# Output projection in token rows, with later loads held back at the start, in a four-layer kernel on eight cores

## What was changed

The projection now takes the attended values as the stationary operand and W_o as the moving one, so y comes out in token rows; alpha is read from rows of `nat_a`, spread over the partitions by a DMA from DRAM; the transposes back (`b_turn_back`) are gone. For that the alpha, f_alpha and bias rows are made in layer 0 instead of during attention, and stored by the sync queue. At the start the sync queue waits until the first block has landed, then issues quarter 1 of the up weights, X of block 0 and the rest. The first up products do the two products with high activations of both tiles before those with low ones. Sequence b = 6 gets its piece of the hyper-network at its own turn.

```diff
...
 
-N_FA, N_BIAS = range(2)
-NAT = 2 * NB
+N_FA, N_BIAS, N_AA = range(3)
+NAT = 3 * NB
 C_NORM, C_AG, C_AB, C_AA, C_FG, C_FB, C_FA, C_LIN = range(8)
...
             "ring_pad", [("ring", [P, SLOTS, PIECE], F32)], [("wd", [P, NB, D], F32), ("wu", [P, NB, D], F32)])
-        (wa_hi, wa_lo), (km1, q1, o0, o1, hy_more, nat), (base_in,) = shared(
+        (wa_hi, wa_lo), (km1, q1, o0, o1, hy_more, nat, nat_a), (base_in,) = shared(
             "up_pad",
...
             [("km1", [P, 2, DC * BS, L], F32), ("q1", [P, DC * BS, 2, L], F32)]
-            + [(n, [P, DC, BT], F32) for n in ("o0", "o1")] + [("hy_more", [P, 2, 2, 512], F32), ("nat", [P, TILES, 2, D], F32)],
+            + [(n, [P, DC, BT], F32) for n in ("o0", "o1")] + [("hy_more", [P, 2, 2, 512], F32), ("nat", [P, TILES, 2, D], F32), ("nat_a", [P, TILES, D], F32)],
             [("base_in", [P, 4, D], F32)])
...
         recip_done, on_made, proj_done = sem("b_recip_done"), sem("b_on_made"), sem("b_proj_done")
-        b_yt_made, b_y_turned, b_resid_done = sem("b_yt_made"), sem("b_y_turned"), sem("b_resid_done")
+        b_yt_made, b_resid_done = sem("b_yt_made"), sem("b_resid_done")
 
...
             sem("nat_" + n) for n in ("cols_made", "turned", "rows_made", "st", "ld"))
-        base_made = sem("base_made")
+        nat_a_ld, base_made = sem("nat_a_ld"), sem("base_made")
         c_bias_made, c_scaled, c_resid_done = sem("c_bias_made"), sem("c_scaled"), sem("c_resid_done")
...
                 sp.dma_start(x_t1[:, :, :], x_turned_1).then_inc(xt1_ld, 16)
+                sp.wait_ge(first_ld, 16)
+                load_up(1)
                 load_x(0)
-                for q in range(1, QUARTERS):
+                for q in range(2, QUARTERS):
                     load_up(q)
...
                 load_ffn(1)
+                sp.wait_ge(nat_rows_made, 1)
+                sp.dma_start(nat_dram, nat_rows[0:NAT, :]).then_inc(nat_st, 16)
                 load_hyper(6)
...
                     load_hyper(2 * i + 4)
+                    if i == 2:
+                        sp.wait_ge(nat_st, 16)
+                        for s in range(2):
+                            rows = nat_dram[(4 + s) * TILES:(5 + s) * TILES].rearrange("r d -> (r d)")
+                            sp.dma_start(nat_a[s * L:(s + 1) * L].rearrange("p t d -> p (t d)"),
+                                         rows.unsqueeze(0).to_broadcast([L, TILES * D])).then_inc(nat_a_ld, 16)
                     load_hyper(2 * i + 5)
...
                 sp.dma_start(base_in[:, :, :], w_base).then_inc(base_ld, 16)
-                sp.wait_ge(nat_st, 16)
                 for s in range(2):
...
                     def columns(kind, c):
-                        return nat_cols[:, c].rearrange("p (s t k) -> p k t s", s=2, t=TILES)[:, kind]
+                        if kind == N_AA:
+                            return nat_cols[:, c, 2 * NB:].rearrange("p (s t) -> p t s", s=2)
+                        return nat_cols[:, c, 0:2 * NB].rearrange("p (s t k) -> p k t s", s=2, t=TILES)[:, kind]
 
...
                         pool.tensor_copy(columns(N_FA, c), by_tile(C_FA, c)).then_inc(cols_made, 1)
+                        pool.tensor_copy(columns(N_AA, c), by_tile(C_AA, c)).then_inc(cols_made, 1)
                         pool.tensor_scalar(columns(N_BIAS, c), by_tile(C_FA, c), out_b[:, c:c + 1], None, ALU.mult).then_inc(cols_made, 1)
...
                 pool.memset(v_bd[:, :, :, :, :].rearrange("p a b c d -> p (a b c d)"), 0.0).then_inc(v_zero, 1)
+                natural_columns()
                 rsqrt_b(0)
                 rsqrt_b(1)
-                natural_columns()
 
...
                 squares(1, sq_made)
+                act.wait_ge(nat_turned, 1)
+                act.activation(nat_rows[0:NAT, :], bank_t[0:NAT, 0:D], ACT.Identity).then_inc(nat_rows_made, 1)
                 gelu_of(2, 3)
...
                         turned_out(b - 1)
-                    if b == 7:
-                        hyper_out(HYPER_AT_B[6])
                     exponent(b)
...
                         values_out(1)
-                    if b not in (0, 6):
+                    if b > 0:
                         hyper_out(HYPER_AT_B[b])
-                    if b == 2:
-                        act.wait_ge(nat_turned, 1)
-                        act.activation(nat_rows[0:NAT, :], bank_t[0:NAT, 0:D], ACT.Identity).then_inc(nat_rows_made, 1)
-                        act.wait_ge(nat_rows_made, 1)
-                        act.dma_start(nat_dram, nat_rows[0:NAT, :]).then_inc(nat_st, 16)
                     if b < 6:
...
                     dve.wait_ge(proj_done, g + 1)
-                    wait(dve, b_y_turned, g)
-                    dve.tensor_tensor(y_t[:, :, :].rearrange("p c (b l) -> p c b l", l=L),
-                                      bank_g[:, :].rearrange("p (c b l) -> p c b l", c=DC, l=L),
-                                      CT[:, C_AA, :, g * BS:(g + 1) * BS].unsqueeze(3).to_broadcast([P, DC, BS, L]),
+                    if g == 0:
+                        dve.wait_ge(nat_a_ld, 2 * 16)
+                    else:
+                        dve.wait_ge(b_resid_done, g)
+                    dve.tensor_tensor(y_t[:, :, :], bank_g[:, :].rearrange("p (i d) -> p i d", d=D), nat_a[:, 2 * g:2 * g + 2],
                                       ALU.mult).then_inc(b_yt_made, 1)
...
                     xs = X[:, 2 * g:2 * g + 2]
-                    dve.wait_ge(b_y_turned, g + 1)
-                    dve.tensor_tensor(xs, bank_t[:, :].rearrange("p (i d) -> p i d", d=D), xs, ALU.add).then_inc(b_resid_done, 1)
+                    dve.wait_ge(b_yt_made, g + 1)
+                    dve.tensor_tensor(xs, xs, y_t[:, :, :], ALU.add).then_inc(b_resid_done, 1)
 
...
                 for b in range(NB):
-                    if b == 7:
-                        b_residual(0)
-                        last_squares(0)
                     shift(b)
...
                         b_scale(0)
+                        b_residual(0)
+                        last_squares(0)
                     if b in (3, 5):
...
                     if T == 0:
-                        dve.wait_ge(b_y_turned, BLOCKS)
+                        dve.wait_ge(b_resid_done, BLOCKS)
                         dve.wait_ge(nat_ld, 2 * 16)
...
                         pe.matmul(a_u[t][:, :], a_hi[:, t, 0], lo[0], start=False, stop=False)
+                    for t in range(2):
                         pe.wait_ge((a_lo_dve, a_lo_pool)[t], 1)
...
 
-                def turn_back():
-                    for i in range(2):
-                        for c in range(DC):
-                            ins = pe.transpose(bank_t[:, i * D + c * P:i * D + (c + 1) * P], y_t[:, c, i * P:(i + 1) * P], ident[:, :])
-                    return ins
-
                 def project(g, which):
...
                         pe.wait_ge(n_hg_made, 1)
+                    else:
+                        pe.wait_ge(nat_rows_made, 1)
                     turn_block(g).then_inc(n_turned, 1)
...
                         pe.wait_ge(b_yt_made, 1)
-                    for o in range(DC):
+                    for i in range(2):
                         for c in range(DC):
-                            ins = pe.matmul(bank_g[:, o * BT:(o + 1) * BT], wb[:, 3, c, o * P:(o + 1) * P],
-                                            attended[g][:, c], start=(c == 0), stop=(c == DC - 1))
+                            ins = pe.matmul(bank_g[:, i * D:(i + 1) * D], attended[g][:, c, i * P:(i + 1) * P], wb[:, 3, c],
+                                            start=(c == 0), stop=(c == DC - 1))
                     ins.then_inc(proj_done, 1)
 
-                def b_turn_back(g):
-                    pe.wait_ge(b_yt_made, g + 1)
-                    if g == 0:
-                        pe.wait_ge(nat_rows_made, 1)
-                    else:
-                        pe.wait_ge(n_hg_made, BLOCKS + 1)
-                    turn_back().then_inc(b_y_turned, 1)
-
                 def natural_turn():
-                    pe.wait_ge(cols_made, 2 * DC)
-                    pe.wait_ge(n_hg_made, BLOCKS)
+                    pe.wait_ge(cols_made, 3 * DC)
+                    pe.wait_ge(a_h_made, DC * TILES)
                     for c in range(DC):
...
                     pe.wait_ge(n_xn_made, 2 * (norm_index("C", g) + 1))
-                    pe.wait_ge(b_resid_done, g + 1)
+                    pe.wait_ge(n_hg_made, BLOCKS + g)
                     turn_block(g).then_inc(n_turned, 1)
...
                 a_down(1)
+                natural_turn()
                 up(2, 3)
...
                     score(b)
-                    if b == 7:
-                        b_turn_back(0)
                     if b == 0:
...
                         turn_probs(b - 1)
-                    if b == 7:
-                        hyper(HYPER_AT_B[6])
                     if b == 2:
...
                         b_out(0)
-                    if b not in (0, 6):
+                    if b > 0:
```

(3 more changed lines are left out.)

## The program it belongs to

```python
# x: (64, 64, 256) f32, cond: (64, 64) f32
def layer0(x, cond):                     # gated feed-forward with quantised activations
    scale = cond @ norm_w.T + 1.0
    h = x * (scale[:, None, :] * rsqrt(mean(x * x, -1) + 1e-6))
    val, gate = split(h @ up_w.T, 2, -1)             # 256 -> 2 x 1024
    h = val * gelu(gate)
    return act_quant(h) @ weight_quant(down_w).T + x
def layer1(x, t):                        # attention (16 heads of 16), then SwiGLU
    a_alpha = (t @ attn_alpha_w.T)[:, None, :]
    x = x + a_alpha * attention(ada_rmsnorm(x, t, attn_gamma_w, attn_beta_w), W_q, W_k, W_v, W_o)
    f_alpha = (t @ ffn_alpha_w.T)[:, None, :]
    return x + f_alpha * (swiglu(ada_rmsnorm(x, t, ffn_gamma_w, ffn_beta_w)) + out_b)
def layer2(x, cond):                     # layer norm, scale, shift, tanh bias
    ...
def layer3(x, h):                        # adapter whose weights are made from the condition
    Wd_b, Wu_b = Wd + 0.1 * (h @ Wdd.T + bdd), Wu + 0.1 * (h @ Wdu.T + bdu)
    return x + relu(x @ Wd_b.T + bd) @ Wu_b.T + bu
```

## The kernel as it stood

| | before |
|---|---|
| runs, us | 141.74, 154.82, 140.44 (median 141.74) |
| profiled execution, us | 140.41, its slowest core's span 138.6 |
| spans of the cores, us | 136.2 to 138.6 |
| granted TensorE clock | 0.998 to 1.000 |
| busy, us: PE, DVE, ACT, POOL | 129.6 (93% of the span), 85.0, 80.9, 53.2 |
| idle TensorE, 0 to 16.5 us | 2.67 |
| idle TensorE, 73.7 to 84.8 us | 1.72 |
| idle TensorE, 84.8 to 138.6 us | 3.58 |

### One profiled run, no edit

The page is one execution under the profiler, slowest core; times in us unless marked ns, Lnnn a source line. Parts: engine busy times, 40 slices in busy tenths (PEclk is TensorE's granted clock), DMA queues, the critical chain, the costliest instruction groups (busy, mean ns, idle before and its releaser), DMA issues.

```text
span 138.6 us, 3015 instructions; the slowest of 8 cores (136.2 to 138.6 us)
## 1 busy us (share of the span) xinstructions
PE 129.6 (93%) x1146; PEld 95.0 (69%) x1146; DVE 85.0 (61%) x182; ACT 80.9 (58%) x169; POOL 53.2 (38%) x76
## 2 busy tenths in 40 slices
PE   6969999999999999999998988999999999999892
PEld 2337786857545785677466646488979899999670
DVE  0077877599698148655385777361635539997730
ACT  4078673994559879885995367452334343334551
POOL 4054987000110005697298010232255458750500
PEclk9999999999999999999999999999999999999999
DMA  3699999994999999999999979999943692000012
GB/s 65 122 385 270 257 296 400 312 336 165 293 239 303 296 371 331 300 369 329 380 322 298 326 177 371 246 261 316 204 130 57 178 341 93 2 0 0 17 66 76
DMA packets 9263, 32.23 MB, mean 232 GB/s; under 512 B 1360, under 2 KB 4192, under 8 KB 6432
## 3 DMA queue, kind: packets, MB, share of 16 engines
q1 hardware_dynamic: 8928, 31.49, 73.7%
q10 hardware_dynamic: 320, 0.54, 1.8%
HBM read 29.39 MB, written 2.64 MB: 231 GB/s over the span
## 4 chain that ended last, share of the span: by engine, by line
PE 64%; ACT 11%; DVE 7%; DMA 7%; POOL 5%; issue 4%; SPq 1%; ACTq 0%; DVEq 0%
PE bank_h L1181 8%; DMA ring<-w_up 7%; PE bank_pair L76 4%; PE bank_pair L78 3%; PE bank_pair L77 3%; PE bank_g L1296 3%; PE bank_g L1201 3%; PE bank_u L1201 3%; PE bank_p L1258 2%; PE bank_pair L1248 2%; PE bank_p L76 2%; PE bank_o L76 2%; PE bank_p L78 2%; PE bank_p L77 2%; PE bank_o L78 2%
## 5 line engine op out<-in xcount | busy, mean ns | idle before, releaser
L499 POOL TENSOR_TENSOR act_lo<-act_f,act_hi 128x256 fp32r<-128x256 f32 x15 | 12.0, 802 | 25.5 <-ACT act_hi L726 25.5
L1181 PE MATMUL bank_h<-ring,small 128*32 128x512 f32 x128 | 16.9, 601 | 0.5 <-ACT hy_out L570 0.5
L491 POOL TENSOR_TENSOR wc_lo<-wc_raw,wc_hi 128x1024 fp32r<-128x1024 f32 x6 | 14.1, 2364 | 4.9 <-ACT wc_hi L577 3.8
L411 POOL TENSOR_SCALAR mean_sq<-sumsq 128x2 f32<-128x2 f32 x6 | 1.5, 246 | 33.0 <-ACT xn L527 32.5
L726 ACT ACTIVATE act_hi<-act_f 128x256 fp32r<-128x256 f32 x16 | 6.7, 418 | 11.5 <-DVE act_f L1000 11.5
L938 DVE TENSOR_REDUCE s_max<-bank_pair 128x8 f32<-128x512 f32 x8 | 5.5, 690 | 8.1 <-PE bank_pair L1248 8.0
L76 PE MATMUL bank_pair<-h_hi,wc_hi 128*128 128x256 f32 x32 | 9.4, 292 | 0.8 <-issue 0.8
L76 PE MATMUL bank_p<-h_hi,wc_hi 128*128 128x256 f32 x32 | 9.2, 288 | 0.1
L78 PE MATMUL bank_p<-h_hi,wc_lo 128*128 128x256 f32 x32 | 8.9, 279 | 0.0
L77 PE MATMUL bank_p<-h_lo,wc_hi 128*128 128x256 f32 x32 | 8.9, 279 | 0.0
L77 PE MATMUL bank_pair<-h_lo,wc_hi 128*128 128x256 f32 x32 | 8.9, 278 | 0.0
(11 more groups left out here) (245 smaller groups left out, 389.8 us busy)
## 6 DMA issues: line engine op xcount, KB each, us to landing
ring<-w_hyper SPq DMA_DIRECT2D x16, 1024.0 KB, 12.1
wc_raw<-w_ffn SPq DMA_DIRECT2D x3, 1024.0 KB, 12.9
ring<-w_up SPq DMA_DIRECT2D x3, 512.0 KB, 10.1
ring<-w_down SPq DMA_DIRECT2D x1, 1024.0 KB, 15.2
wb<-w_attn SPq DMA_DIRECT2D x1, 1024.0 KB, 17.8
adapter_weights<-hy_out SPq DMA_DIRECT2D x16, 64.0 KB, 9.8
adapter_weights<-hy_more SPq DMA_DIRECT2D x16, 64.0 KB, 9.6
nat<-natural_rows SPq DMA_DIRECT2D x2, 512.0 KB, 12.9
```

The costliest lines, as they stand in the source:

```text
L491: pool.tensor_tensor(wc_lo[:, i, cols], wc_raw[:, i, cols], wc_hi[:, i, cols].bitcast(F32), ALU.subtract).then_inc(ffn_lo_made, 1)
L499: pool.tensor_tensor(act_lo[:, m], act_f[:, m % 2], act_hi[:, m].bitcast(F32), ALU.subtract).then_inc(act_lo_made, 1)
L1181: ins = pe.matmul(bank_h[32 * j:32 * (j + 1), :], cond2[:, :], slot_of(HYPER_PIECE[k])[:, j * 512:(j + 1) * 512], start=True, stop=True)
```

## On the chip

The edit cost 1.9% of the run time.

| | before | changed |
|---|---|---|
| runs, us | 141.74, 154.82, 140.44, 140.30 | 143.38, 143.56, 142.32, 143.48 |
| median, us | 141.09 | 143.43 |
| ratio, 95% interval | | 1.0193 (1.0146 to 1.0240) |
| span of the slowest core, profiled execution, us | 138.6 | 141.5 |
| shortest and longest core in it, us | 136.2, 138.6 | 135.7, 141.5 |

In some executions one die runs at a granted clock near 0.83 and the time is some 14 us longer; those are left out of every ratio, as is any run over 1.5% above the fastest of its kernel.

What follows compares the result with a forecast made beforehand. The prediction took TensorE, busy 93% of the span, as the bound. It summed -1.1 (transposes) - 0.8 (idle time) + 0.4 (start) = -1.5 us from 140.4 to 141.7 measured, predicting 139.5 us, range 137.9 to 141.3.

Steps and rivals of the forecast that it cites:

- charged the start with "0.4 us": Start of the kernel: later loads of quarter 1, quicker first landings and reordered first products together cost 0.4 us.
- this hole: Load stream at the start: a gap opens before quarter 1 of the up weights; counted within the 0.4 us.
- The tenths that it hoped for: Start: the first block and quarter 0, landing near 7 us, meet less traffic and gain some tenths.
- Gain of the projection: Output projection and feed-forward: 1.1 us of transposes removed and 0.8 us of TensorE idle time given back.
- The 1.1 us of transposes: Eight transposes of y_t leave TensorE's chain, four at 77.21 (0.66 us) and four in the feed-forward (0.44 us).
- The 0.8 us of idle time "given back": Around the first projection: of 1.72 us TensorE idle, 0.8 returns because VectorE adds the residual without waiting for transposes.
- Reordered first products: First up products in the new order fill TensorE's 0.50 us wait at 9.78; counted within the start's 0.4 us.
- Moving the natural rows: Turn of natural columns moves from about 57.9 to 36 us: 0.3 us lost, as much TensorE work gone later, about nothing.
- The other side: Delayed stream lands later quarters and condition weights over 3 us late, TensorE starves, near 143 us; slower by over 2%: 0.07.

## Looking back

### Why the prediction was wrong

**Main cause: the new start, 2.1 us, where the prediction charged 0.4.** With only the start changed in the kernel before, it took 1.0149 of its time (1.0123 to 1.0176), 2.1 us; with the start left as it was and everything else changed, 0.9971 (0.9944 to 0.9998). The product, 1.0119, is what the whole change measured on that chip (1.0117); on the first chip it was 1.0193. The step that failed is the sentence that charged the start with "0.4 us". This step is the larger part of the miss and gives it its sign: on that chip a gain of 1.5 us was forecast and a loss of 1.6 measured, and of this difference the start makes about 1.7 us and the rest of the change, told below, about 1.5. Why the first chip lost more (1.0193) is open; the two intervals overlap.

**It has two halves that end in the same wait.** Holding the quarters until the first block had landed cost 1.0 us (with X issued ahead of the hold, 1.0040 against 0.9971 with the old start). Putting quarter 1 ahead of X with no hold at all cost 0.7 us (1.0021, 0.9973 to 1.0070, against 0.9971, 0.9944 to 0.9998), which these intervals do not keep clear of nothing, and 1.4 us by the means of all ten runs. The two halves make 1.7 of the 2.1 us; the rest is in the noise or comes of both together. Both delay what ScalarE needs before its copy of quarter 1. In the changed kernel's slowest core X was issued at 6.96 us and landed at 13.39, after quarter 1, which was there at 11.9; in the kernel before, on the same core, the squares were through by 10.9 us and the copy of quarter 1 ran at 11.3. The prediction looked at the landing of quarter 1 alone and passed over the fact that ScalarE squares X ahead of it in its own program. In the one comparable run with the squares moved behind the copies (141.11 us) a wait of up to 1.8 us for a gated product, which also needs X, stood in the place of part of the first wait; by its time that run decides nothing.

**A held load starts late by more than its hold.** On the slowest core the loads went out at 6.6 us, and between 7 and 9 us the core received 32 GB/s where it had received 368. The load issued ahead of them landed at 7.6 us, and from 7.5 to 8.5 us nothing arrived. The Trainium skill, "DMA: Bandwidth & Descriptors", section "Anatomy of one DMA — SWDGE (gpsimd) path", says that DMA engines do not wait on semaphores, but that the wait happens on the issuing sequencer before dispatch. The trace agrees: the sync queue itself stood for 5.0 us at the hold, and what it then issued at 6.59 us brought no bytes into the gap before 8.5. The prediction named this hole but gave it a price in tenths. The tenths that it hoped for were there: over the eight cores the first product of layer 0 started at 8.31 us in the mean instead of 8.50 (one execution each). What came behind the hole cost far more.

**It took a mean where the slowest core counts.** In the profiled execution four of eight cores (0, 2, 5, 6) had their held loads issued at about 5 us, kept TensorE fed with a wait of at most 0.6 us and ended at 135.7 to 136.6 us. The other four issued at 5.6 to 6.6 us, got X 5.7 to 6.4 us later instead of 3.6 to 4.2, stalled for 2.1 to 4.0 us and ended at 139.9 to 141.5. A wait for a landing passes the spread of the landings on to everything behind it. The late cores are not always the same, but the four slowest are one of each pair 0-1, 2-3, 4-5, 6-7 in all four runs on the first chip, and the two of a pair end 3.8 us apart in the mean; on the second chip it was 1.1 us in 19 runs of the kernel before and 2.1 with only the start changed. On cores 3 and 4 nothing arrived from 7 to 8 us; cores 2 and 5 received 303 to 393 GB/s in that stretch of their own spans. That the two of a pair take traffic from each other would fit this, but is not shown.

**The clock.** On core 7, after 3.96 us of idle TensorE, the granted clock was 0.64 and then 0.51 (1.2 GHz) from 16 to 20 us, and the next stage took 10.0 us instead of the 9.0 of a core that had stalled for 2.1 us and kept its clock. That is 1.0 us on top of the stall. It goes with the new start: a core with a mean granted clock of 0.988, as core 7 has here, is in all eight runs of the changed kernel on both chips and in the four that the ratio uses with only the start changed; it is in none of the eight that the ratio uses with the old start and all else changed, and in two of 23 such runs of the kernel before on the second chip. In 11 of the 12 with the new start it was the slowest core or level with it. The Trainium skill, "TensorE: Matmul & The Clock Gate", section "What's actually happening", says that the throttled clock is the default and activity releases it; by that rule a pause at the start costs twice. The trace agrees on cores 7 and 4, which stalled for 4.0 and 3.3 us; core 3 stalled for 3.0 us and core 1 for 2.1, and both kept 1.00. The prediction had no term for it.

**Gain of the projection: 1.9 us forecast, 0.8 found in the mean core and 0.4 in the kernel.** With the old start and all else changed the mean core went from 137.1 to 136.3 us, the kernel to 0.9971. The 1.1 us of transposes nearly held: on core 6 the stretch from the first projection to the feed-forward lost 0.6 us (10.42 to 9.81), the feed-forward 0.4 (42.88 to 42.49 in that kernel). The 0.8 us of idle time "given back" did not come. The forecast read 1.72 us of idle on core 3, which had a gap of 0.54 us inside the projection that no other core had: it took 11.13 us for the stretch, the seven others 10.41 or 10.42. On core 6 the idle time was 1.21 us before and 1.12 after. One wait went and another came: before, a piece of the hyper-network waited 0.49 us for the copy of the last one; after, the transposes of the next block waited 0.5 us for the normalised X, since TensorE reached them 1.1 us sooner after the projection and could start only 0.6 us sooner. Here are the two, before and then with the old loads, both on core 6 (timeline):

```profile
78.12 1.06 PE L1181 MATMUL bank_h<-ring,small 128*32 128x512 f32 x8 [0.49 <-ACT hy_out L570]
```

```profile
78.61 0.66 PE L1194 MATMUL bank_t<-ident,xn 128*128 128x128 f32 x4 [0.53 <-DVE xn L848]
```

**What the slowest core lost again.** The forecast had no term for the loads of the hyper-network's weights. In the kernel before no core waits for them. In the profiled execution with the old start and all else changed the slowest core (number 5, 137.7 us) waits 1.0 us for them, and no other core waits; the late cores of the other pairs ended at 136.7 or 136.8. In the changed kernel core 1 waits 3.0 us in all, cores 3 and 4 0.9 and 0.2; with the hold alone taken out the slowest core waits 0.7 us. With only the start changed no core waits, so the wait seems to come with the rest of the change; but two more profiled executions with the new projection, one of them the changed kernel once more, have none. Whether the 0.5 MB of alpha rows, the sync queue's waits for them or the moved piece cause it was not tried.

**Reordered first products: the wait stayed.** The forecast had them fill the 0.50 us wait of TensorE at 9.78 us on core 3. That wait stands before the second product, high activations times low weights, and this product is the second in both orders: only what follows it was moved. The wait is still there where the weights are late, here on core 1 of the changed kernel, and of 0.49 us on core 7 with the old start:

```profile
9.05 0.50 PE L1153 MATMUL bank_pair<-wa_lo,a_hi 128*128 128x512 f32 x1 [0.47 <-POOL wa_lo L485]
```

**Moving the natural rows: a small loss, not nothing.** The forecast had 0.3 us lost on ScalarE and won back later on TensorE. ScalarE's 0.36 us copy cost nothing visible: the wait for the quantised values was 0.47 us before and 0.48 to 0.50 after. TensorE's own two transposes made layer 0 0.2 us longer (18.50 to 18.70 us on core 6, from the conditions to the transposes of the next stage) and were hardly won back: from the first scores to the first projection both kernels take 25.2 us, because the keys that follow wait for VectorE's conditioned block there anyway.

**The other side.** The way to a slower end that the prediction named, a starved TensorE in the first 25 us and 143 us, comes nearest to what happened, at 143.4 us. TensorE starved, but behind X, and that way gave the later quarters and the condition weights the blame. The condition weights were used 4.2 us later on core 7 (25.6 for 21.4 us), but no core waited over 0.23 us for them. That the figure was met so closely is luck. The loss of 1.9% on the first chip stays just under the 2% beyond which the prediction gave 0.07.

**Open.** Why the same loads land in 4 us on one core and 6 on another, and why one core of each pair is the late one, was not tried, nor what delays the weights of the hyper-network, nor whether the reordered first products gain anything elsewhere.

### What to carry to other kernels

Before a load is held back to let another through, follow every engine's own program from its landing, and price the hole that the hold leaves in the queue; the 256 KB of X landed at 13.4 us instead of 9.9 on the slowest core here. Where a kernel's time is that of the slowest of eight cores, a term that is nothing on half of them still counts in full. Idle time that an engine shows next to a removed piece of work is given back only if nothing else is ready to be waited for: name the next releaser before it is put in the sum. Read such idle time on more than one core, as one core alone had 0.54 us more of it here. And before a reordering is credited with filling a wait, check that it puts work ahead of that wait.

### What the runs showed of the hardware that was not expected

- One load of 256 KB, issued together with three of 512 KB, took 3.6 to 4.2 us on four cores and 5.7 to 6.4 us on the other four of the same execution.
- Stalls of TensorE near 12 us were followed by the lower clock on some cores (core 7, 4.0 us; core 4, 3.3 us, with 0.54 from 16 to 18 us) and not on others (core 1, 2.1 us; core 3, 3.0 us, at 1.00 throughout). With only the start changed, a stall of 2.4 us on core 0 was followed by 0.55 from 16 to 18 us and one of 2.5 us on core 6 was not.
- The four slowest cores were one of each pair 0-1, 2-3, 4-5, 6-7 in all four runs of the changed kernel on the first chip, in the eight that the ratio uses with the old start, and in 16 of 19 of the kernel before; of all ways to pick four of eight cores, 16 in 70 are like that.
